# A two-layer graph network on one core: tables padded to 128 rows, finer transfers, and another order of layer 1's step with ScalarE clearing the sum banks

## The chip, the cores and the metric

The kernel runs on one core of one Trainium2 chip. The metric is device time in microseconds, the median of several executions. PE is the matrix engine (TensorE), DVE is VectorE, ACT is ScalarE, POOL is GpSimd, SP is SyncE, which only issues transfers. Each engine works through its own instruction list in order and waits for the others by semaphores.

## What is computed

There are 3125 nodes with 256 numbers each and 50000 edges, sorted by destination (cut from the reference; `H` is 8 heads of 32):

```python
h = jnp.maximum(_layernorm(x, axis=-1), 0.0)
x = x + segment_sum((h @ W)[src] * edge_weight[:, None], dst) + b              # layer 0
h = jnp.maximum(_layernorm(x, axis=-1), 0.0)                                   # layer 1, on h
q, k, v = h @ Wq + bq, h @ Wk + bk, h @ Wv + bv                                # by head
logits = jnp.sum(q[dst] * k[src], axis=-1) / np.sqrt(HD)
ex = jnp.exp(logits - segment_max(logits, dst)[dst])
out = segment_sum(v[src] * (ex / (segment_sum(ex, dst)[dst] + 1e-16)), dst)
y = _layer_norm(h + (out + h @ Wskip + bskip) @ Wo + bo, g1, be1)
x = x + _layer_norm(y + jax.nn.relu(y @ W1 + b1) @ W2 + b2, g2, be2)
```

## The kernel before

**Tiling.** Nodes are cut into `NC` = 25 classes of `PN` = 125, one node per partition. Edges are cut into `T` = 416 tiles of 128, one edge per partition, and the tiles into `C` = 26 chunks of `CT` = 16. Each chunk touches at most three classes, named by the registers loaded from `CUVW`; every tile has a role 0 to 2 that says which of the three its destinations belong to.

**Layer 0** (lines 932 to 1101). GpSimd gathers the rows of `h0_tab` by `src`, one indirect transfer per tile (line 511). PE adds them into per-class sums through one-hot matrices (`sums0`, line 1398). As each class ("slot") is complete it goes through the layer's weight, the normalisation and the matrices of layer 1; SP stores keys and values to `kv_tab`, the residual and the skip part to `ux_tab`, and queries, split into three bf16 parts, to `q_tab` (`store_slot`, line 378). Each of these three is a transfer of 125 rows.

**Layer 1** (lines 516 to 545, 630 to 764 and 1104 to 1708) is a loop of steps `c` from -1 to 30. The order in which the parts of several chunks stand in a step is written out by hand, once for each engine; a part is called with the chunk it works on, so `rows(c - 1, 0)` in step `c` belongs to the chunk before. For one chunk the parts are:

- GpSimd gathers 16 tiles of `kv_tab` (2 KB a row, line 539) into one of two halves of `KV`. From the third chunk on, gather 4k of a chunk waits until `rows(c - 2, k)` has read the tiles that it overwrites. After the fourth gather of a chunk GpSimd does `attention` (line 520) for the class that has just been completed: node sums times the reciprocal that VectorE made in `inverse_sums`.
- SP loads the destination positions (`load_tiles`, 512 KB as one transfer into one of two halves of `LB`), the three classes' queries (`load_queries`, three transfers of 125 rows into one of two halves of `QB`), the run breaks, the residual rows (`load_ux`), and stores the result (`store_out`).
- ScalarE builds the one-hots from them (`node_to_edge`, `edge_to_node`), the exponentials (`exps`, `carry_exp`), and the relus and norms of the closing part.
- PE brings the queries to the edges (`queries`, line 1539, two tiles at a time into bank 0 or 1). VectorE multiplies them with the gathered keys (`products`, line 1111) and sums by head (`logits`, line 1118).
- The maximum over each destination's edges is a scan forward and a scan backward on VectorE over the transposed logits, with PE carrying values between: `logits_across`, `forward_ends`, `to_heads`, `forward_carry`, `forward_starts`, `to_tiles`, `forward`, `backward_ends`, `to_heads`, `backward_carry`, `to_tiles`, `backward`, `max_by_edge`, `minus_max`.
- VectorE scales the gathered values by the exponentials (`rows(c, 0)` to `rows(c, 3)`, line 1222, four tiles each); `denominators` puts the exponentials beside them. PE adds the tiles into three banks, one per class (`sums(c, 0)` to `sums(c, 15)`, line 1605), after `zero_b` has cleared the banks by three matmuls with zeros (line 1593). VectorE adds the banks to the node sums (`adds_b`, line 1235); `rescale` (line 1244) first multiplies the sums of a class carried over from the chunk before, by `factors`, which come from `carry_diff`, `carry_exp`, `carry_diag` and `carry`.
- The closing part for a completed class: `attention`, `attention_across`, `output`, `residual`, `stats1`, `norm1`, `norm_across`, `up`, `relus`, `down`, `stats2`, `norm2`, `store_out`.

On each engine what stands first in the list goes first, so an early wait holds up all that is behind it.

## Time and profile before

| | us |
|---|---|
| Median of three runs | 1339.12 (1336.27 to 1339.72) |
| Profiled execution, its own time | 1335.81 |
| Its span, first to last instruction | 1334.0 |
| PE, DVE, ACT, POOL busy in the span | 1087.9, 889.3, 549.0, 856.2 |
| First gather of `h0_tab` to layer 1's first gather of `kv_tab` | about 46 to 592.31 |
| Layer 1, from that gather to the end | 592.31 to 1334.0 |

The page's averages hide that the stages differ, so the rows further down are taken from stretches: one step of layer 1 (the one whose gathers begin at 923.93), 21 steps of it, and the passage from layer 0 to layer 1. A row of the timeline gives start, duration, engine, line, operation, target and sources, and in brackets how long the engine had been idle and what ended that. A sequence of equal instructions is one row with their count.

### The profile page before, as it was taken

Reading aid. Unit: us, or ns where it says so; the run is one execution under the profiler, and the core shown is the slowest. Engines: PE = TensorE matmul, PEld = TensorE weight load, DVE = VectorE, ACT = ScalarE, POOL = GpSimd, SP = SyncE. Lnnn points to the kernel's source line nnn. Section 1 sums busy time; section 2 is a strip of 40 time slices with the busy share of each in tenths; the row PEclk is TensorE's granted clock in tenths of the full one; section 3 lists DMA queues with packets and bytes.
Section 4 is the critical chain, followed back from the end, with each engine's and each line's share of the span. In section 5 each row is a group of like instructions: output and inputs, shape, how many; then the busy total and the mean of one; then the engine's idle time right before and its main releaser. Section 6 shows DMA issues by size and latency. Waiting matters only on the chain.

```text
span 1334.0 us, 22100 instructions
## 1 busy us (share of the span) xinstructions
PE 1087.9 (82%) x5442; PEld 791.0 (59%) x5442; DVE 889.3 (67%) x2353; ACT 549.0 (41%) x1500; POOL 856.2 (64%) x885
## 2 busy tenths in 40 slices
PE   0269777878878778755779999999999999999996
PEld 0156545555545445423456777777777777777875
DVE  7727454454454454335778888888888889888862
ACT  3101111111111111132646766676667667666752
POOL 2477777777777777727566666666666666666500
PEclk9998779788788887787889999999999999999999
DMA  8363464444444454438766777777777777777500
GB/s 255 112 207 116 143 189 143 142 155 141 143 155 139 146 157 135 149 118 275 222 212 210 222 220 226 222 222 217 216 218 218 220 221 218 215 228 220 173 15 20
DMA packets 104559, 239.20 MB, mean 179 GB/s; under 512 B 18159, under 2 KB 51291, under 8 KB 104442
## 3 DMA queue, kind: packets, MB, share of 16 engines
q0 software_dynamic: 53504, 164.28, 41.3%
q1 hardware_dynamic: 50938, 73.51, 17.3%
q8 instruction: 55, 0.90, 0.3%
q14 instruction: 62, 0.51, 0.1%
HBM read 212.81 MB, written 24.92 MB: 178 GB/s over the span
## 4 chain that ended last, share of the span: by engine, by line
PE 29%; POOL 26%; DMA 17%; issue 15%; DVE 9%; ACT 1%; DVEq 1%; POOLq 0%; SPq 0%; ACTq 0%
POOL gather_region L539 21%; PE ps L1398 13%; DMA gather_region<-h_tab,src_e 11%; DMA gather_region<-kv_tab,src_e 4%; POOL gather_region L511 3%; PE ps L1426 3%; PE ps L1433 3%; PE ps L1605 2%; POOL slot_region L520 2%; PE ps L1664 2%; DVE wide_region L1111 1%; PE ps L1539 1%; DVE node_sums L1235 1%; PE ps L1650 1%; DMA final_region<-q_tab 1%
## 5 line engine op out<-in xcount | busy, mean ns | idle before, releaser
L539 POOL DMA_INDIRECT gather_region<-kv_tab,src_e x416 | 415.6, 999 | 240.4 <-issue 115.4
L511 POOL DMA_INDIRECT gather_region<-h_tab,src_e x416 | 397.7, 956 | 144.5 <-issue 91.1
L1398 PE MATMUL ps<-gather_region,wide_region 128*128 128x256 f32 x832 | 268.9, 472 | 96.5 <-DMA gather_region<-h_tab,src_e 92.5
L1398 PEld LDWEIGHTS ps<-gather_region,wide_region 128*128 128x128 f32 x832 | 187.1, 238 | 170.2 <-issue 142.6
L1605 PE MATMUL ps<-wide_region,slot_region 128*128 128x264 f32 x832 | 262.5, 415 | 6.8 <-issue 5.4
L1539 PE MATMUL ps<-final_region,slot_region 128*128 x1248 | 185.9, 284 | 48.7 <-DMA final_region<-q_tab 26.0
L1111 DVE TENSOR_TENSOR wide_region<-gather_region,ps 128x512 f32<-128x512 f32 x208 | 141.9, 682 | 79.2 <-DMA gather_region<-kv_tab,src_e 44.8
L1539 PEld LDWEIGHTS ps<-final_region,slot_region 128*128 128x128 bf16 x1248 | 123.2, 100 | 109.6 <-issue 69.2
L1605 PEld LDWEIGHTS ps<-wide_region,slot_region 128*128 128x128 f32 x832 | 136.6, 193 | 26.1 <-issue 12.4
L1118 DVE TENSOR_REDUCE logits<-wide_region 128x16 f32<-128x512 f32 x208 | 140.0, 674 | 0.2
L649 ACT ACTIVATE wide_region<-iota_j,loc_e 128x128 f32<-128x128 f32 x416 | 131.9, 393 | 0.1
L1222 DVE TENSOR_TENSOR wide_region<-gather_region,exps 128x1024 f32<-128x1024 f32 x104 | 126.2, 1214 | 0.2 <-ACT exps L681 0.2
L936 DVE TENSOR_SCALAR wide_region<-iota_j,loc_e,w_e 128x128 f32<-128x128 f32 x416 | 111.8, 360 | 0.1
L640 ACT ACTIVATE slot_region<-slot_region 128x512 bf16<-128x512 f32 x104 | 65.5, 630 | 86.7 <-PE ps L1539 84.4
L1650 PE MATMUL ps<-slot_region,w_up 128*128 128x128 f32 x800 | 98.3, 276 | 3.1 <-DVE slot_region L1298 1.8
L973 DVE TENSOR_TENSOR slot_region<-ps,wide_region 128x512 f32<-128x512 f32 x25 | 17.3, 691 | 124.1 <-PE ps L1426 124.1
L1650 PEld LDWEIGHTS ps<-slot_region,w_up 128*128 128x128 f32 x800 | 95.2, 192 | 5.5 <-ACT slot_region L713 2.0
L1664 PE MATMUL ps<-w_down,slot_region 128*128 128x256 f32 x400 | 94.2, 379 | 0.0
L1664 PEld LDWEIGHTS ps<-w_down,slot_region 128*128 128x128 f32 x400 | 74.1, 190 | 9.3
L945 DVE TENSOR_TENSOR gather_region<-ps,gather_region 128x256 f32 x78 | 32.9, 422 | 65.6 <-PE ps L1398 56.9
L636 ACT ACTIVATE slot_region<-final_region,minus_p 128x512 f32<-128x512 bf16 x104 | 74.4, 715 | 3.1 <-issue 2.2
L653 ACT ACTIVATE slot_region<-wide_region 128x512 f32<-128x512 f32 x104 | 65.5, 630 | 5.6 <-PE ps L1605 2.4
(294 smaller groups left out, 1214.8 us busy)
## 6 DMA issues: line engine op xcount, KB each, us to landing
final_region<-q_tab SPq DMA_DIRECT2D x78, 187.5 KB
final_region<-loc_lin SPq DMA_DIRECT2D x26, 512.0 KB, 6.8
gather_region<-h_tab,src_e POOLq DMA_INDIRECT x416, 3.7
gather_region<-kv_tab,src_e POOLq DMA_INDIRECT x416, 4.5
kv_tab<-slot_region SPq DMA_DIRECT2D x25, 250.0 KB
ux_tab<-slot_region SPq DMA_DIRECT2D x25, 250.0 KB
slot_region<-ux_tab SPq DMA_DIRECT2D x25, 250.0 KB
q_tab<-slot_region SPq DMA_DIRECT2D x25, 187.5 KB
```

The costliest lines, as they stand in the source:

```text
L511: pool.indirect_dma_start(G0[:, par * CT + j, :], None, h0_tab, bass.IndirectOffsetOnAxis(src_e[:, t:t + 1], 0)).then_inc(landed[(par * CT ...
L539: pool.indirect_dma_start(KV[:, par * CT + j, :], None, kv_tab, bass.IndirectOffsetOnAxis(src_e[:, t:t + 1], 0)).then_inc(landed[(par * CT ...
L649: last = A_(AB[:, t, :], iota_j[:, :], ACT.Abs, bias=loc_e[:, e:e + 1], scale=-1.0)
L936: last = V.tensor_scalar(A0[:, c % 2, 4 * g + t, :], iota_j[:, :], loc_e[:, e:e + 1], w_e[:, e:e + 1], ALU.is_equal, ALU.mult)
L1111: V.tensor_tensor(PR[:, u % 2], KV[:, par * CT + 2 * u:par * CT + 2 * u + 2, 0:D], bank(u % 2).rearrange("p (t d) -> p t d", d=D), ALU.mul ...
L1118: V.tensor_reduce(L[:, c % 2, 2 * u:2 * u + 2, :], PR[:, u % 2].rearrange("p t (h d) -> p t h d", d=HD), AX.X, ALU.add).then_inc(S["logit_ ...
L1222: V.tensor_tensor(R[:, k, :, :, 0:HD], KV[:, j:j + 4, D:2 * D].rearrange("p t (h d) -> p t h d", d=HD), EX[:, c % 2, 4 * k:4 * k + 4, :].u ...
L1398: mm(one(sums_a(par), r[t]), A0[:, par, j, :], G0[:, par * CT + j, :], start=False, stop=True, skip_group_check=True).then_inc(S["l0_mm"], 1)
L1539: last = mm(bank(u % 2)[:, t * D:(t + 1) * D], OT[:, k % 2, e, :], rows[:, x * D:(x + 1) * D], start=(x == 0), stop=(x == 2))
L1605: mm(one(SUMS_B[:, :, 0:AW], sum_role[t]), A1[:, k % 2, t, :], R[:, k, t].rearrange("p h d -> p (h d)"), start=False, stop=True, skip_grou ...
L1650: last = mm(bank(7)[:, m % 4 * P:(m % 4 + 1) * P], W1[:, b, m * P:(m + 1) * P], N1T[:, b * P:(b + 1) * P], start=(b == 0), stop=(b == 1))
L1664: last = mm(bank(7)[:, 0:D], F1[:, m, :], W2[:, m, :], start=False, stop=(m == FK - 1), skip_group_check=True)
```

## The change

Three things are changed together.

*Tables and transfers.* `q_tab` and `ux_tab` get 128 rows per class, so their stores and loads are of 128 rows; the memsets of `QB` and `UXI` and the semaphore that SP waited for go. `kv_tab` keeps 125 rows per class, but a store of it is split into 112 and 13 rows, and so is the store of the result. `LB` has one buffer in place of two, loaded in four pieces of 128 KB, each as soon as `node_to_edge` has read the piece before. Four semaphores of weights become one.

*The order of layer 1's step* is rewritten on PE, ScalarE, VectorE and SP, and GpSimd's `attention` stands after the second gather of a chunk. The class registers of the additions, of `rescale` and of `inverse_sums` are loaded in one place (`late_classes`).

*Clearing.* `zero_b` is one ScalarE operation over the three banks, after the additions of the chunk before; only chunk 0's banks are still cleared by PE. Some small VectorE operations take another form: `pick_start` becomes one accumulating operation, and `ends` and `c_sel` are made by `tensor_tensor` with a repeated column in place of `tensor_scalar`. ScalarE's own list changes in many places, of which the diff shows the one around `zero_b`: `edge_to_node(., 2)` and `edge_to_node(., 3)` go to the head of the next step, with `norm1_scale`, `norm1` and `deviation2` behind them and ahead of `exps`.

```diff
+    PH = PN - PN % 16
...
-    q_tab = scratch("q_tab", (N, 3 * D), bf16)
-    ux_tab = scratch("ux_tab", (N, 2 * D), f32)
+    q_tab = scratch("q_tab", (NC * P, 3 * D), bf16)
+    ux_tab = scratch("ux_tab", (NC * P, 2 * D), f32)
...
-        LB = carve(FIN, at, [2, CE], bf16)
+        LB = carve(FIN, at, [CE], bf16)
...
-                rows = bass.ds(sp.snap(n * PN), PN)
+                rows = bass.ds(sp.snap(n * PN), PH)
+                padded = bass.ds(sp.snap(n * P), P)
+                rest = bass.ds(sp.snap(n * PN + PH), PN - PH)
                 sp.wait_ge(S["sl_kv"], k + 1)
-                q(kv_tab[rows, :], KVO[0:PN, k % 2, :]).then_inc(kv_st[k % 2], 16)
+                q(kv_tab[rows, :], KVO[0:PH, k % 2, :]).then_inc(kv_st[k % 2], 16)
+                q(kv_tab[rest, :], KVO[PH:PN, k % 2, :]).then_inc(kv_st[k % 2], 16)
                 sp.wait_ge(S["sl_u"], k + 1)
                 sp.wait_ge(S["sl_xb"], k + 1)
-                q(ux_tab[rows, :], UXO[0:PN, k % 2, :]).then_inc(ux_st[k % 2], 16)
+                q(ux_tab[padded, :], UXO[:, k % 2, :]).then_inc(ux_st[k % 2], 16)
                 sp.wait_ge(S["sl_bits"], 2 * (k + 1))
                 sp.wait_ge(S["sl_left"], 2 * (k + 1))
-                q(q_tab[rows, :], Q3[0:PN, k % 2, :]).then_inc(q_st[k % 2], 16)
+                q(q_tab[padded, :], Q3[:, k % 2, :]).then_inc(q_st[k % 2], 16)
...
-            def load_tiles(c):
-                par = c % 2
-                ge(sp, S["ob_ready"], G4 * (c - 1))
-                q(LB[:, par, :], loc_lin[c * CE:(c + 1) * CE].partition_broadcast(P)).then_inc(lb_in[par], 16)
+            def load_tiles(c, k):
+
+                part = slice(4 * P * k, 4 * P * (k + 1))
+                ge(sp, S["ob_ready"], G4 * (c - 1) + k + 1 if c > 0 else 0)
+                q(LB[:, part], loc_lin[c * CE + 4 * P * k:c * CE + 4 * P * (k + 1)].partition_broadcast(P)
+                  ).then_inc(lb_in[k], 16)
...
-                    q(QB[0:PN, par, r, :], q_tab[bass.ds(n * PN, PN), :]).then_inc(qb_in[par], 16)
+                    q(QB[:, par, r, :], q_tab[bass.ds(n * P, P), :]).then_inc(qb_in[par], 16)
...
-                q(out[bass.ds(n * PN, PN), :], OUTB[0:PN, k % 2, :]).then_inc(out_st[k % 2], 16)
+                q(out[bass.ds(n * PN, PH), :], OUTB[0:PH, k % 2, :]).then_inc(out_st[k % 2], 16)
+                q(out[bass.ds(n * PN + PH, PN - PH), :], OUTB[PH:PN, k % 2, :]).then_inc(out_st[k % 2], 16)
...
-            for c in range(2, C + 5):
-                if c < C:
-                    load_tiles(c)
-                    load_queries(c)
-                    load_breaks(c)
-                k = c - 6
+            for c in range(C + 5):
+                if c + 1 < C:
+                    load_tiles(c + 1, 0)
+                if 2 <= c + 1 < C:
+                    load_breaks(c + 1)
+                if c + 1 < C:
+                    load_tiles(c + 1, 1)
+                k = c - 5
                 if 0 <= k < NC:
                     store_out(k)
                     if k + 2 < NC:
                         load_ux(k + 2)
-            sp.wait_ge(out_st[0], 16 * len(range(0, NC, 2)))
-            sp.wait_ge(out_st[1], 16 * len(range(1, NC, 2)))
+                if c + 1 < C:
+                    load_tiles(c + 1, 2)
+                    load_tiles(c + 1, 3)
+                if c + 2 < C:
+                    load_queries(c + 2)
...
-                        if j == 3 and 0 <= c - 4 < NC:
+                        if j == 1:
...
+            def zero_b(c):
+
+                if not 1 <= c < C:
+                    return
+                act.wait_ge(S["ag_added"], 3 * c)
+                A_(SUMS_B[:, :, 0:AW], ones[:, 0:1].unsqueeze(2).to_broadcast([P, 3, AW]), ACT.Copy, scale=0.0
+                   ).then_inc(S["z_ready"], 1)
...
                 relus(c - 4, 0)
-                denominators(c - 1, 1)
-                edge_to_node(c - 1, 0)
-                denominators(c - 1, 2)
-                node_to_edge(c + 1, 1)
+                zero_b(c - 1)
                 factors(c - 1)
-                denominators(c - 1, 3)
                 edge_to_node(c - 1, 1)
...
-                V.memset(QB[:, :, :, :], 0.0).then_inc(S["q_ux_clear"], 1)
...
-                link(V.tensor_tensor(pick[:, k, :], bank(2)[:, at_:at_ + CT], sel_t[:, :], ALU.mult))
-                link(V.tensor_reduce(start[:, k:k + 1], pick[:, k, :], AX.X, ALU.add))
+                link(V.scalar_tensor_tensor(pick[:, k, :], bank(2)[:, at_:at_ + CT], 1.0, sel_t[:, :], ALU.mult, ALU.mult,
+                                            accum_out=start[:, k:k + 1]))
...
+            def add_b(c, r):
+                if not 0 <= c < C:
+                    return
+                if r == 0:
+                    dve.wait_ge(S["ag_done"], CT * (c + 1))
+                    ge(dve, S["scaled"], c + 1)
+                ge(dve, S["ag_added"], 3 * c + r)
+                s_ = one(ACCB, late[r])
+                V.tensor_tensor(s_, SUMS_B[:, r, 0:AW], s_, ALU.add).then_inc(S["ag_added"], 1)
...
             for c in range(-1, C + 5):
+                backward(c - 1)
+                products(c, 2)
+                products(c, 3)
+                logits(c, 2)
                 carry_diff(c - 1)
+                minus_mean(c - 4)
+                minus_max(c - 1)
                 stats2(c - 5)
                 logits(c, 3)
                 products(c, 4)
-                backward(c - 1)
+                norm2(c - 5)
+                rows(c - 1, 0)
                 logits(c, 4)
-                norm2(c - 5)
+                add_b(c - 2, 0)
+                add_b(c - 2, 1)
                 products(c, 5)
-                minus_max(c - 1)
-                rescale(c - 2)
                 products(c, 6)
+                add_b(c - 2, 2)
+                carry_diag(c - 1)
+                inverse_sums(c - 3)
                 logits(c, 5)
-                rows(c - 1, 0)
                 logits(c, 6)
-                carry_diag(c - 1)
                 products(c, 7)
-                adds_b(c - 2)
                 logits(c, 7)
-                inverse_sums(c - 3)
                 rows(c - 1, 1)
+                products(c + 1, 0)
                 forward_ends(c)
-                products(c + 1, 0)
                 rows(c - 1, 2)
                 forward_carry(c)
                 forward_starts(c)
-                products(c + 1, 1)
-                logits(c + 1, 0)
+                rows(c - 1, 3)
+                late_classes(c - 1)
                 forward(c)
                 backward_ends(c)
+                rescale(c - 1)
+                products(c + 1, 1)
                 residual(c - 3)
-                rows(c - 1, 3)
+                backward_carry(c)
+                logits(c + 1, 0)
                 logits(c + 1, 1)
                 stats1(c - 3)
-                products(c + 1, 2)
-                backward_carry(c)
-                logits(c + 1, 2)
-                products(c + 1, 3)
-                minus_mean(c - 3)
...
-            def zero_b(c):
-                if not 0 <= c < C:
-                    return
-                ge(pe, S["ag_added"], 3 * c)
-                for r in range(3):
-                    mm(SUMS_B[:, r, 0:AW], zb[:, 0:P], zb[:, 0:AW], start=True, stop=True, skip_group_check=True)
...
+                    if k == 0:
+
+                        ge(pe, S["z_ready"], c)
+                        if c == 0:
+                            for r in range(3):
+                                mm(SUMS_B[:, r, 0:AW], zb[:, 0:P], zb[:, 0:AW], start=True, stop=True,
+                                   skip_group_check=True)
...
             for c in range(-1, C + 5):
-                sums(c - 2, 3)
-                to_tiles(c - 1, 0)
-                sums(c - 2, 4)
-                queries(c, 3)
-                sums(c - 2, 5)
-                down(c - 5, 0)
-                to_heads(c - 1, 1)
-                sums(c - 2, 6)
-                down(c - 5, 1)
-                queries(c, 4)
-                sums(c - 2, 7)
-                to_tiles(c - 1, 1)
-                sums(c - 2, 8)
-                queries(c, 5)
-                norm_across(c - 4)
-                sums(c - 2, 9)
-                sums(c - 2, 10)
-                max_by_edge(c - 1)
-                queries(c, 6)
-                sums(c - 2, 11)
-                up(c - 4, 0)
-                sums(c - 2, 12)
-                sums(c - 2, 13)
-                sums(c - 2, 14)
                 queries(c, 7)
-                sums(c - 2, 15)
+                queries(c + 1, 0)
                 carry(c - 1)
-                queries(c + 1, 0)
                 up(c - 4, 1)
-                zero_b(c - 1)
+                attention_across(c - 3)
                 logits_across(c)
                 sums(c - 1, 0)
+                sums(c - 1, 1)
+                sums(c - 1, 2)
+                sums(c - 1, 3)
+                to_heads(c, 0)
                 queries(c + 1, 1)
-                sums(c - 1, 1)
-                attention_across(c - 3)
-                to_heads(c, 0)
-                sums(c - 1, 2)
+                sums(c - 1, 4)
+                output(c - 3)
+                to_tiles(c, 0)
+                down(c - 4, 0)
+                to_heads(c, 1)
+                sums(c - 1, 5)
+                sums(c - 1, 6)
+                sums(c - 1, 7)
+                sums(c - 1, 8)
+                to_tiles(c, 1)
                 queries(c + 1, 2)
-                output(c - 3)
+                queries(c + 1, 3)
+                down(c - 4, 1)
+                max_by_edge(c)
+                queries(c + 1, 4)
+                queries(c + 1, 5)
+                sums(c - 1, 9)
+                sums(c - 1, 10)
+                sums(c - 1, 11)
+                norm_across(c - 3)
+                sums(c - 1, 12)
+                sums(c - 1, 13)
+                sums(c - 1, 14)
+                sums(c - 1, 15)
+                queries(c + 1, 6)
+                up(c - 3, 0)
```

The order shows what this does at two places. In its rows `wide_region` holds the products `PR`, the scaled values `R` and the one-hots `AB`, `gather_region` the gathered rows `KV`, `node_sums` the sums `ACCB`, `slot_region` the buffers of the closing part, and `ps` the eight banks that PE writes. The lines are those of each kernel: 1111, 1118, 1213, 1222, 1244 and 1235 before are 1133, 1140, 1235, 1244, 1277 and 1269 after.

VectorE, in a step of the middle, before, up to `rows(c - 1, 0)` (the last row, line 1222):

```order
L1293 SCALAR_TENSOR_TENSOR slot_region<-ps,fmv,g_rows 128x256
L1298 SCALAR_TENSOR_TENSOR slot_region<-slot_region,frs 128x256
L1111 TENSOR_TENSOR wide_region<-gather_region,ps 128x512
L1213 TENSOR_TENSOR logit_minus_max<-logits,ps 128x128
L303 TENSOR_LOAD class_rows
L1244 ISA
L1244 SCALAR_TENSOR_TENSOR node_sums<-fac,node_sums 128x264
L1111 TENSOR_TENSOR wide_region<-gather_region,ps 128x512
L1118 TENSOR_REDUCE logits<-wide_region 128x16
L1222 TENSOR_TENSOR wide_region<-gather_region,exps 128x32x32
```

The same place after; `rows(c - 1, 0)` is the row of line 1244:

```order
L1310 SCALAR_TENSOR_TENSOR fnm<-fmv,frs 128x1
L1235 TENSOR_TENSOR logit_minus_max<-logits,ps 128x128
L1317 BN_STATS fst<-ps 128x6
L1319 BN_AGGR fmv<-fst 128x2
L1140 TENSOR_REDUCE logits<-wide_region 128x16
L1133 TENSOR_TENSOR wide_region<-gather_region,ps 128x512
L1325 SCALAR_TENSOR_TENSOR slot_region<-ps,fmv,g_rows 128x256
L1330 SCALAR_TENSOR_TENSOR slot_region<-slot_region,frs 128x256
L1244 TENSOR_TENSOR wide_region<-gather_region,exps 128x32x32
L1140 TENSOR_REDUCE logits<-wide_region 128x16
L1269 ISA
L1269 TENSOR_TENSOR node_sums<-ps,node_sums 128x264 x2
```

Before, `products(c, 5)` and `products(c, 6)` stand ahead of `rows(c - 1, 0)`, with a logits and `rescale`: seven of the eight products of the next chunk. Now the last of them is `products(c, 4)`, and two of the three additions to the node sums (line 1269) follow soon behind `rows(c - 1, 0)`, without a load of registers.

PE, in the same step, before, from the second half of `up` on (line 1650; 1593 clears the banks, 1552 is `logits_across`, 1605 `sums`, 1539 `queries`):

```order
L1650 MATMUL ps<-slot_region,w_up 128x128 x8
L1593 MATMUL ps<-zeros_b 128x264 x3
L1552 MATMUL ps<-ident,logits 128x128
L1612 TENSOR_LOAD role_row
L1613 ISA
L1605 ISA
L1605 MATMUL ps<-wide_region,slot_region 128x264
L1539 ISA
L1539 MATMUL ps<-final_region,slot_region 128x256
```

The same place after, from `carry` on (1618; 1683 is `up`, 1654 `attention_across`, 1585 `logits_across`, 1638 `sums`):

```order
L1618 MATMUL ps<-c_diag,c_sel 128x8
L1683 MATMUL ps<-slot_region,w_up 128x128 x8
L1654 MATMUL ps<-ident,slot_region 128x128 x2
L1585 MATMUL ps<-ident,logits 128x128
L1645 TENSOR_LOAD role_row
L1646 ISA
L1638 ISA
L1638 MATMUL ps<-wide_region,slot_region 128x264
L1638 ISA
L1638 MATMUL ps<-wide_region,slot_region 128x264
```

The three clearing matmuls stand no longer between `up` and `logits_across`, `attention_across` has moved ahead of it, and four `sums` follow each other where one stood between a clearing and a `queries`.

## Rows read from the trace of the kernel before

**Rows 1.** Stretches: span; busy us (count) of PE, PEld, DVE, ACT, POOL; clock; DMA

```profile
923.93:950.23 26.30, 24.52 (x153) 19.05 (x151) 22.64 (x55) 17.02 (x49) 16.44 (x18) 1.00 0.71 214
688.10:1240.61 552.51, 528.60 (x3231) 409.17 (x3232) 474.85 (x1129) 365.54 (x1037) 366.09 (x358) 0.99 0.72 218
```

**Rows 2.** Page, costliest groups: GpSimd's gathers, busy, mean ns, idle before

```profile
L539 POOL DMA_INDIRECT gather_region<-kv_tab,src_e x416 | 415.6, 999 | 240.4 <-issue 115.4
L511 POOL DMA_INDIRECT gather_region<-h_tab,src_e x416 | 397.7, 956 | 144.5 <-issue 91.1
```

**Rows 3.** Timeline of GpSimd, steps from 923.93 and 950.23

```profile
923.93 0.94 POOL L539 DMA_INDIRECT gather_region<-kv_tab,src_e  x1 [4.93 <-DVE wide_region L1222]
925.18 0.95 POOL L539 DMA_INDIRECT gather_region<-kv_tab,src_e  x1 [0.30 <-issue]
...
950.23 0.94 POOL L539 DMA_INDIRECT gather_region<-kv_tab,src_e  x1 [5.42 <-DVE wide_region L1222]
...
954.93 1.39 POOL L520 TENSOR_TENSOR slot_region<-node_sums,rd 128x256 f32<-128x256 f32 x1
```

**Rows 4.** Timeline of VectorE in the same step

```profile
928.89 0.42 DVE L1124 TENSOR_TENSOR_SCAN f1s<-breaks,ps 128x128 f32<-128x128 f32 x1
...
931.84 0.69 DVE L1111 TENSOR_TENSOR wide_region<-gather_region,ps 128x512 f32<-128x512 f32 x1 [2.25 <-DMA gather_region<-kv_tab,src_e]
...
934.71 0.69 DVE L1111 TENSOR_TENSOR wide_region<-gather_region,ps 128x512 f32<-128x512 f32 x1 [0.25 <-DMA gather_region<-kv_tab,src_e]
...
936.11 0.17 DVE L1159 TENSOR_REDUCE start<-pick 128x1 f32<-128x16 f32 x1
...
947.54 0.68 DVE L1111 TENSOR_TENSOR wide_region<-gather_region,ps 128x512 f32<-128x512 f32 x1
948.14 0.68 DVE L1118 TENSOR_REDUCE logits<-wide_region 128x16 f32<-128x512 f32 x1
948.74 1.22 DVE L1222 TENSOR_TENSOR wide_region<-gather_region,exps 128x1024 f32<-128x1024 f32 x1
...
951.11 0.69 DVE L1111 TENSOR_TENSOR wide_region<-gather_region,ps 128x512 f32<-128x512 f32 x1 [0.44 <-PE ps L1539]
952.26 1.58 DVE L1235 TENSOR_TENSOR node_sums<-ps,node_sums 128x264 f32 x3 [0.46 <-issue]
...
954.54 0.20 DVE L1256 RECIPROCAL rd<-rde 128x8 f32<-128x8 f32 x1
```

**Rows 5.** Timeline of PE in the same step

```profile
928.02 0.51 PE L1593 MATMUL ps<-zeros_b 1*128 1x264 bf16 x3
...
934.41 0.61 PE L1605 MATMUL ps<-wide_region,slot_region 128*128 128x264 f32 x2
...
948.92 1.50 PE L1605 MATMUL ps<-wide_region,slot_region 128*128 128x264 f32 x6
```

**Rows 6.** Landing of `kv_tab` gathers, stretch 923.9 to 934

```profile
DMA to landing us min/median/max: 4.5/5.1/6.9
```

**Rows 7.** Landing of `kv_tab` gathers, stretch 936 to 946

```profile
DMA to landing us min/median/max: 3.5/3.8/4.2
```

**Rows 8.** Timeline of SP: the loads of queries

```profile
925.30 1.26 SPq L413 DMA_DIRECT2D final_region<-q_tab  x3
```

**Rows 9.** Waits of SP: us in total, times, longest

```profile
SPq L406 <- DVE b2s L1124: 418.5, 24, 20.2
```

**Rows 10.** ScalarE's groups by shape, 688 to 1240

```profile
L640 ACT ACTIVATE slot_region<-slot_region 128x512 bf16<-128x512 f32 x84 | 52.9, 630 | 46.2 <-PE ps L1539 44.2
```

**Rows 11.** Chain that ended last, 560 to 720: start, us, what

```profile
589.48 6.13 DMA q_tab<-slot_region
598.11 12.90 DMA final_region<-q_tab
```

**Rows 12.** Timeline of GpSimd at the start of layer 1

```profile
592.31 0.95 POOL L539 DMA_INDIRECT gather_region<-kv_tab,src_e  x1 [21.91 <-DMA kv_tab<-slot_region]
...
638.82 0.94 POOL L539 DMA_INDIRECT gather_region<-kv_tab,src_e  x1 [6.83 <-DVE wide_region L1222]
```

101 lines of the change are left out of this document (52 added, 49 removed).

## Prediction

> **What bounds the kernel now.** I read the stages first. In layer 0 GpSimd issues 416 gathers at 0.956 us each, and the 144.5 us between them is almost all the fixed 0.3 us between two issues [rows 2]: 542 us in which no buffer is late, so this stage runs at GpSimd's own pace and nothing of this change touches that pace. Layer 1 is 26 steps. From the third to the last, GpSimd's first gathers stand at 688.10 and 1240.61, so 21 steps take 552.5 us, 26.31 us each; no engine fills such a step: PE is busy 24.52 of 26.30, VectorE 22.64, ScalarE 17.0, GpSimd 16.4, and PE's granted clock is 1.00, the upper level of 2.4 GHz [rows 1].
>
> What closes the step is a loop through GpSimd and VectorE. GpSimd issues 16 gathers (`kv_tab` rows) and then stands still for 4.93 and 5.42 us until VectorE's `rows(.,0)` (line 1222) frees the buffer of two steps ago [rows 3]. Follow one turn: first gather at 923.93; VectorE starts the products of that pair at 931.84, after waiting 2.25 us for its DMA; then it works without a gap over 0.25 us to the end of `rows(.,0)` at 948.74 + 1.22 = 949.96 [rows 4]; the next first gather stands at 950.23 [rows 3]. That is 7.91 + 18.12 + 0.27 = 26.30 us, the whole step. The second gather was issued at 925.18, so 6.7 us pass until its data can be used.
>
> **The new order on VectorE.** `rows(c-1, 0)` moves from behind `products(c, 6)` to behind `products(c, 4)`. Out of the 18.12 us from the first products to the end of `rows(.,0)` come two products and two logits (0.60 from start to start, as at 947.54, 948.14 and 948.74), one reduction of `pick` at each of two places (0.20 with its hand-over, row 936.11), and the 0.25 us wait; `forward_ends` comes in, 0.70 (the scan at 928.89 and its successor) [rows 4]. So 18.12 - 2.40 - 0.40 - 0.25 + 0.70 = 15.8. The other half, from the end of `rows(.,0)` to the next first products, holds two logits and two products more and `forward_ends` no longer: about 7.3 us, and there the 0.46 us of register loading ahead of the three additions goes [rows 4], since `late_classes` loads them while `rows(.,3)` runs. Two edges of the loop are then left: 7.91 + 15.8 + 0.27 = 24.0 if the gather's landing stays, and VectorE's own 15.8 + 7.3 = 23.1 if it does not hold VectorE up. `tensor_tensor` with a repeated column in place of `tensor_scalar`, and the sum in `pick_start` by an accumulating form, are priced at nothing beyond this; the neighbours of the same shape lie within 0.1 us of what they replace.
>
> **PE.** The three clearing matmuls leave, 0.51 us [rows 5]. The 16 `sums` of a step stand today in 13 runs, 11 of them single; afterwards in 5. A single one takes 0.61, a run of three 1.50, that is 0.50 each: 8 breaks fewer at 0.11 is 0.9 us at best, nothing at worst. PE's work per step goes from 24.5 to between 23.1 and 24.0.
>
> **ScalarE clears the banks.** 3 x 264 columns in one operation, an operation that the trace does not show. A 512-column one takes 0.630 us [rows 10]; scaled to 792 that is 0.97, and not below 0.63; I take 0.9. ScalarE has 9 us of idle time in a step [rows 1], so its sum matters little; its place does: it waits for the last of the three additions of the step before, and behind it stand `factors`, `edge_to_node(.,1)` and the copy of `attention_across`. PE asks for the cleared banks only after the next `queries`, `carry`, `up` and `logits_across`, about 7 us of PE's work after the last `sums` that the additions wait for; additions with the two products between them (2.8) and clearing (0.9) make 3.7. Covered by some 3 us; if that cover were gone the step would grow by up to 0.9.
>
> **GpSimd.** `attention` moves from behind the fourth gather to behind the second. Its input, the reciprocal, was ready at 954.74, 4.8 us after `rows(.,0)` ended, with waits of 0.44 and 0.46 us in it [rows 4]; I expect 3.9 in the new order. GpSimd is at `attention` 2.5 us after `rows(.,0)`, so it will stand about 1.4 us there, queued ahead of 14 gathers. Its step is then 3.9 + 1.7 (attention's 1.4 with the hand-overs [rows 3]) + 14 x 1.28 + 0.3 = 23.8, where 1.28 is 0.999 busy and 0.277 between issues [rows 2].
>
> **Transfers.** Three loads of 125 rows of `q_tab` are issued at 925.30 [rows 8]. The gathers of 923.9 to 934 land in 5.1 us (median), those of 936 to 946 in 3.8 [rows 6, 7]. If the padded loads disturb no longer, up to 1.3 us leave the 7.91; if the width has no part in it, nothing. I take half, which makes the loop 23.4. The Trainium skill ("DMA: Bandwidth & Descriptors", section "Why a DMA increments its semaphore by 16 and not by 1") says that a transfer from SP is dealt to the largest number of engines up to 16 that divides its outer count: 5 for 125 rows, 16 for 128 or 112, 13 for the rest of 13. By that rule the whole 1.3 us would go and the loop would be 22.7; the trace here shows the late landings, not the single engines. SyncE gets four more transfers a step, each some 0.4 us to issue, and spends 418.5 us of the run waiting at one line alone [rows 9], which hides them.
>
> **One step after.** Floors of 23.1 to 24.0 (PE), 23.1 (VectorE), 23.8 (GpSimd), 22.7 to 24.0 (loop). Where four in-order chains are this close, each passes small waits on; I take 24.1, a gain of 2.2 a step and 46 us over 21 steps.
>
> **The start of layer 1.** GpSimd's first gather waits 21.91 us, until 592.31, for the last `kv_tab` store; GpSimd's third batch comes at 638.82, after a wait of 6.83 us for `rows(0, 0)` [rows 12]. In between the last `q_tab` store takes 6.13 us and the first load 12.90 us, until 611.0, on the chain of work that ends last [rows 11]. With a store that lands 2 us earlier and loads in half the time, 32 gathers at 1.25 us from 590.3 end at 630.3, and `rows(0, 0)` now needs only ten gathers of the second batch. Gain 8 us; 3 if the loads stay as long. The two steps up to 688.10 are near GpSimd's pace already and give 3. The memsets that leave VectorE lie beside waits and give nothing. **The tail**, 93.4 us from the last first gather to the end, has no gathers to wait for: 1 us, from -1 to +3.
>
> Sum: 46 + 8 + 3 + 1 = 58. The profiled execution took 1335.81 us and becomes 1278; the median of the runs shown, 1339.12, lies 3.3 above it, so the forecast is 1281.
>
> **Rivals.** *The engines hold each other up.* PE at 23 to 24 and VectorE at 23 wait for each other in turns (`backward` for `to_tiles`, `minus_max` for `max_by_edge`) and the step stays at 25.4: 19 + 8 + 1 gives 1311. For it: PE is busy 93% already. Against it: the new order puts 1 to 3 us of other work between each such pair. *Padding does nothing.* The landings stay and with them a step of 24.4 and a start that gains 3: 40 + 3 + 3 + 1 gives 1292. *The floors are reached.* Step 23.3, 63 + 8 + 4 + 3 gives 1261; for it speaks that the whole landing term may go. *Slower: GpSimd stands at `attention`.* Its step is X + 20.0, with X from the end of `rows(.,0)` to the reciprocal. The additions ahead of the reciprocal wait for PE's sixteenth `sums`; if PE runs late, X grows and all 14 gathers behind move with it, where before the fourth gather hid up to 5 us. At X = 6.3 the step is today's, at 6.9 the other 12 us are used up too; at 7.2 the time is 1339.12 + 19 - 12 = 1346. Against it: X is 3.9 by the rows, and the additions now come two operations later than `rows(.,0)`. *Nothing moves*, if such a wait takes just the gain: 1339.
>
> **How the numbers follow.** Forecast 0.58; padding without effect 0.10; floors 0.10; engines holding each other up 0.13; slower 0.06; no change 0.03. A measurement of this kernel can tell 0.3% from no change, 4 us; the first four are faster by more: 0.91, against 0.03 and 0.06. The forecast's own range, steps of 23.5 to 24.7 with the start between 3 and 8, is 1266 to 1299; to hold 8 in 10 the range takes in the padding rival and most of the third: 1264 to 1312.
>
> **What would show it.** Right: 24 us between first gathers; GpSimd's wait for line 1222's successor under 1 us and a new one of 1 to 2 us for the reciprocal; third batch near 631; landings within 0.5 us of each other through a step; PE without clearing matmuls after the first step. Wrong: PE waiting for ScalarE's clear or for `a1_ready`, VectorE waiting for `max_done` or `tiles_done` over 1 us a step, or a wait for the reciprocal over 3 us.

## The result

The changed kernel takes 1282.53 us (median of four runs, 1277.77 to 1285.35) against 1338.19 us before: a ratio of 0.9571, interval 0.9542 to 0.9599. The forecast was 1281, range 1264 to 1312. The profiled execution took 1280.7 us with a span of 1278.9, so the terms of the sum can be laid beside each other in the two spans (1334.0 and 1278.9, a difference of 55.1):

| term | forecast | measured |
|---|---|---|
| step, from the fifth first gather to the last (21 steps) | 24.1 us | 24.32 us |
| gain of the 21 steps | 46 | 41.8 |
| start of layer 1, to the third batch | 8 | 8.9 |
| the two steps behind it | 3 | 1.9 |
| tail | 1 | 2.4 |
| sum | 58 | 55.1 |

The stretches of the changed kernel that answer to [rows 1] (columns: span; busy us and count of PE, PEld, DVE, ACT, POOL; clock; DMA share; GB/s). One step, 21 steps, the tail:

```profile
919.87:944.33 24.46, 23.93 (x155) 19.66 (x153) 22.62 (x55) 18.28 (x52) 17.33 (x18) 1.00 0.78 236
...
677.26:1187.95 510.69, 498.06 (x3161) 406.99 (x3160) 472.09 (x1130) 380.81 (x1061) 360.11 (x358) 1.00 0.79 237
1187.95:1278.90 90.95, 78.47 (x481) 66.10 (x478) 54.30 (x134) 49.26 (x155) 21.27 (x20) 0.99 0.25 73
```

PE is busy 23.93 of 24.46 us, where it was 24.52 of 26.30. GpSimd no longer stands 5 us ahead of its first gather [rows 3]; its timeline in the same step, and at the start of layer 1 [rows 12]:

```profile
919.87 0.94 POOL L554 DMA_INDIRECT gather_region<-kv_tab,src_e  x1 [0.92 <-DVE wide_region L1244]
921.12 0.95 POOL L554 DMA_INDIRECT gather_region<-kv_tab,src_e  x1 [0.30 <-issue]
923.48 0.62 POOL L535 TENSOR_TENSOR slot_region<-node_sums,rd 128x256 f32<-128x256 f32 x1 [1.42 <-DVE rd L1288]
...
944.32 0.94 POOL L554 DMA_INDIRECT gather_region<-kv_tab,src_e  x1 [0.92 <-DVE wide_region L1244]
```

```profile
588.46 0.94 POOL L554 DMA_INDIRECT gather_region<-kv_tab,src_e  x1 [17.06 <-DMA kv_tab<-slot_region]
...
629.91 0.95 POOL L554 DMA_INDIRECT gather_region<-kv_tab,src_e  x1 [0.30 <-issue]
```

VectorE in that step (line 1244 is `rows`, 1133 `products`, 1288 the reciprocal, 1180 `pick_start`):

```profile
918.39 1.22 DVE L1244 TENSOR_TENSOR wide_region<-gather_region,exps 128x1024 f32<-128x1024 f32 x1
...
923.10 0.20 DVE L1288 RECIPROCAL rd<-rde 128x8 f32<-128x8 f32 x1
...
927.03 0.69 DVE L1133 TENSOR_TENSOR wide_region<-gather_region,ps 128x512 f32<-128x512 f32 x1
...
931.91 0.17 DVE L1180 SCALAR_TENSOR_TENSOR pick<-ps,sel_t 128x16 f32<-128x16 f32 x1 [0.58 <-PE ps L1600]
...
936.74 0.17 DVE L1180 SCALAR_TENSOR_TENSOR pick<-ps,sel_t 128x16 f32<-128x16 f32 x1 [0.27 <-PE ps L1603]
...
942.83 1.22 DVE L1244 TENSOR_TENSOR wide_region<-gather_region,exps 128x1024 f32<-128x1024 f32 x1
```

Read the loop as before: first gather 919.87, first products 927.03, end of `rows(.,0)` 942.83 + 1.22 = 944.05, next first gather 944.32. The first products no longer wait for a transfer. They have little to spare, though. The gathers 0 and 1 issued from 944.3 land 5.2 to 5.6 us after their issue:

```profile
DMA to landing us min/median/max: 5.2/5.4/5.6
```

Gather 1 is issued at 945.57 and so lands by about 951.2; the products that need it start at 951.27. The experiments show how much hangs on that spare time of some tenths of a microsecond.

### The profile page after: what moved, and what is told of

Read it like the earlier page. It is cut to its first block, busy times and chain, and to the rows that moved or that the text cites. A ratio compares the mean times of both kernels' runs of the same rounds, so it can differ in the third digit from the quotient of the medians.

```text
span 1278.9 us, 22172 instructions
## 1 busy us (share of the span) xinstructions
PE 1059.5 (83%) x5367; PEld 790.0 (62%) x5367; DVE 882.7 (69%) x2351; ACT 566.2 (44%) x1525; POOL 856.9 (67%) x885
## 4 chain that ended last, share of the span: by engine, by line
PE 64%; DMA 14%; POOL 8%; DVE 5%; issue 5%; ACT 2%; SPq 0%; DVEq 0%; ACTq 0%
PE ps L1638 16%; DMA gather_region<-h_tab,src_e 12%; PE ps L1433 11%; PE ps L1572 10%; PE ps L1683 7%; PE ps L1697 7%; POOL gather_region L524 5%; POOL gather_region L554 3%; PE ps L1461 2%; PE ps L1468 2%; PE ps L1662 2%; PE ps L1694 1%; DMA wide_region<-in_L_gnn_Wq 1%; DVE wide_region L960 1%; PE ps L1423 1%
## 5 line engine op out<-in xcount | busy, mean ns | idle before, releaser
L554 POOL DMA_INDIRECT gather_region<-kv_tab,src_e x416 | 432.5, 1040 | 164.0 <-issue 106.7
L1433 PEld LDWEIGHTS ps<-gather_region,wide_region 128*128 128x128 f32 x832 | 184.2, 235 | 171.8 <-issue 145.2
L1638 PE MATMUL ps<-wide_region,slot_region 128*128 128x264 f32 x832 | 219.0, 403 | 3.9 <-issue 2.8
L1572 PE MATMUL ps<-final_region,slot_region 128*128 x1248 | 174.8, 283 | 28.8 <-DMA final_region<-q_tab 13.1
L1638 PEld LDWEIGHTS ps<-wide_region,slot_region 128*128 128x128 f32 x832 | 152.4, 195 | 32.6 <-issue 10.4
L1133 DVE TENSOR_TENSOR wide_region<-gather_region,ps 128x512 f32<-128x512 f32 x208 | 138.9, 681 | 21.8 <-PE ps L1572 14.0
L1140 DVE TENSOR_REDUCE logits<-wide_region 128x16 f32<-128x512 f32 x208 | 134.4, 666 | 0.9
L668 ACT ACTIVATE slot_region<-wide_region 128x512 f32<-128x512 f32 x104 | 65.6, 630 | 41.5 <-PE ps L1638 39.0
L744 ACT ACTIVATE slot_region<-ps,b_new 128x128 f32<-128x128 f32 x200 | 56.8, 370 | 50.6 <-PE ps L1683 50.6
```

What stands on the lines that cost most here:

```text
L554: pool.indirect_dma_start(KV[:, par * CT + j, :], None, kv_tab, bass.IndirectOffsetOnAxis(src_e[:, t:t + 1], 0)).then_inc(landed[(par * CT ...
L1133: V.tensor_tensor(PR[:, u % 2], KV[:, par * CT + 2 * u:par * CT + 2 * u + 2, 0:D], bank(u % 2).rearrange("p (t d) -> p t d", d=D), ALU.mul ...
L1140: V.tensor_reduce(L[:, c % 2, 2 * u:2 * u + 2, :], PR[:, u % 2].rearrange("p t (h d) -> p t h d", d=HD), AX.X, ALU.add).then_inc(S["logit_ ...
L1433: mm(one(sums_a(par), r[t]), A0[:, par, j, :], G0[:, par * CT + j, :], start=False, stop=True, skip_group_check=True).then_inc(S["l0_mm"], 1)
L1572: last = mm(bank(u % 2)[:, t * D:(t + 1) * D], OT[:, k % 2, e, :], rows[:, x * D:(x + 1) * D], start=(x == 0), stop=(x == 2))
L1638: mm(one(SUMS_B[:, :, 0:AW], sum_role[t]), A1[:, k % 2, t, :], R[:, k, t].rearrange("p h d -> p (h d)"), start=False, stop=True, skip_grou ...
```

## Experiments

### Padding alone, order alone

`pad_only` is the kernel before with this alone (and the same for `ux_tab` and the result; the memsets go):

```diff
-                q(kv_tab[rows, :], KVO[0:PN, k % 2, :])
+                q(kv_tab[rows, :], KVO[0:PH, k % 2, :])
+                q(kv_tab[rest, :], KVO[PH:PN, k % 2, :])
-                    q(QB[0:PN, par, r, :], q_tab[bass.ds(n * PN, PN), :])
+                    q(QB[:, par, r, :], q_tab[bass.ds(n * P, P), :])
```

> The kernel before with the padding and the split stores alone: q_tab and ux_tab with 128 rows a class, their stores and loads of 128 rows, kv_tab and the result stored as 112 and 13 rows, no memsets of QB and UXI; the order of the step, PE's clearing and the 512 KB load of LB stay. Theory of the prediction (the order carries the gain, the padding only shortens the landings): the gathers early in a step land in 4.4 us or less in place of 5.1, the step goes from 26.31 to between 25.0 and 26.0, layer 1 starts 4 to 6 us earlier, 1310 to 1325 us. Rival, the padding carries it: a step under 24.8 and a time under 1300. Rival, padding does nothing to the step: 26.2 to 26.4 and 1331 to 1335.

`order_only` is the changed kernel with the reverse of that edit.

> The changed kernel with transfers of 125 rows again (q_tab, ux_tab, kv_tab and the result in one piece each, memsets back); the new order, ScalarE's clearing and the LB pieces stay. Theory of the prediction: the step is 24.3 to 24.7 (PE is busy 98% of it and the first products have about 0.6 us to spare for later landings), the start is given back, 5 us: 1286 to 1298. Rival, the padding carries it: a step over 25.5 and a time over 1315.

| | us | ratio to before | step | third batch |
|---|---|---|---|---|
| before | 1338.48 | | 26.31 | 638.8 |
| `pad_only` | 1310.34 | 0.9801 (0.9764 to 0.9839) | 25.41 | 635.8 |
| `order_only` | 1330.62 | 0.9945 (0.9922 to 0.9967) | 25.78 | 649.8 |
| changed kernel | 1282.53 | 0.9571 (0.9542 to 0.9599) | 24.32 | 629.9 |

For `pad_only` the theory's step and time held (the start came 3 us earlier, not 4 to 6), and so did its landings: eight gathers from 942.58 on land in a median of 4.2 us, where it was 5.1 [rows 6].

```profile
DMA to landing us min/median/max: 3.5/4.2/5.2
```

For `order_only` the theory misses. The rival's step and time came (over 25.5 and over 1315), but what the rival says, that the padding carries the gain, does not hold beside `pad_only`, which has half of it. The padding alone is worth 28 us and the order alone 8, but together they give 56: 20 us belong to neither. The step of `order_only` is over 1 us longer than the theory's 24.3 to 24.7, and its start is 11 us later than before, where the theory only gave back 5. Waits of `order_only` (waiting engine and line, what for, us in total, times, longest): the steady steps, then the start, then GpSimd's third batch.

```profile
DVE wide_region L1133 <- DMA gather_region<-kv_tab,src_e: 23.2, 17, 3.3
```

```profile
PE ps L1572 <- DMA final_region<-q_tab: 24.3, 1, 24.3
...
ACT slot_region L649 <- DMA final_region<-loc_lin: 15.2, 1, 15.2
```

```profile
649.84 0.94 POOL L552 DMA_INDIRECT gather_region<-kv_tab,src_e  x1 [16.98 <-DVE wide_region L1244]
```

In most steps the products wait for a gather again, up to 3.3 us; 14 of the 21 steps are 25.2 to 29.9 us long, the other seven 24.3 to 24.6. At the start ScalarE waits 15.2 us for the pieces of `LB`: with one buffer the second chunk's positions are loaded now, issued behind the queries and `ux_tab`, where before both chunks' were there since layer 0.

The wait alone does not make a step of 29.9 us. In that step, from 1028.99, gathers 0 and 1 land after 5.3 and 8.9 us and VectorE's first products stand 3.27 us. PE, which needs the `forward_ends` behind them, stands 2.58 us, and then its granted clock is 0.50 in place of 1.00 (1.2 in place of 2.4 GHz) for over 6 us. A pair of `sums` there takes 1.24 us (0.71 in the changed kernel), and VectorE waits 2.29 us for PE where it waits 0.58 in the changed kernel's step:

```profile
DMA to landing us min/median/max: 5.3/7.1/8.9
```

```profile
1039.29 0.69 DVE L1133 TENSOR_TENSOR wide_region<-gather_region,ps 128x512 f32<-128x512 f32 x1 [3.27 <-DMA gather_region<-kv_tab,src_e]
...
1045.88 0.17 DVE L1180 SCALAR_TENSOR_TENSOR pick<-ps,sel_t 128x16 f32<-128x16 f32 x1 [2.29 <-PE ps L1600]
```

```profile
1040.58 0.22 PE L1591 MATMUL ps<-ends,sel_h 128*8 128x16 f32 x2 [2.58 <-DVE ends L1157]
...
1042.36 1.24 PE L1638 MATMUL ps<-wide_region,slot_region 128*128 128x264 f32 x2
```

```profile
1028.99:1058.91 29.92, 26.93 (x155) 21.55 (x154) 22.71 (x55) 18.27 (x52) 16.09 (x18) 0.89 0.66 196
1040.60:1047.00 6.40, 6.29 (x22) 4.42 (x23) 3.93 (x10) 3.86 (x12) 4.46 (x5) 0.50 0.81 247
```

So a late gather can cost twice, by the wait and by a slower PE behind it: 3.27 and the 1.71 more for PE are 5.0 of the 5.6 us by which this step is too long. Behind the first of the 21 steps, the four longest of `order_only` (28.1 to 29.9 us) and the two longest of the kernel before (27.7 and 27.8 us) have a mean clock of 0.89 to 0.94; all others of both, and all of the changed kernel, have 1.00. VectorE's waits for line 1600 in 21 steps, `order_only` and the changed kernel, put the price at some 0.3 us a step (an estimate, 5.6 us in 21):

```profile
DVE pick L1180 <- PE ps L1600: 18.0, 21, 2.3
```

```profile
DVE pick L1180 <- PE ps L1600: 12.4, 21, 0.7
```

How the 125 rows are dealt out can be counted. Beside the data the trace holds packets of 4 bytes on the queue of SyncE's transfers, 57 in the step of [rows 1] and 173 in the changed kernel's. 57 is 5 for each of five 125-row transfers (three loads of queries, `ux_tab`, the result) and 16 each for `LB` and the run breaks; 173 is 16 for each of ten transfers and 13 for the 13 rows. These are the numbers of engines, 5, 16 and 13, in the rule of the Trainium skill ("DMA: Bandwidth & Descriptors", section "Why a DMA increments its semaphore by 16 and not by 1") that the prediction quoted; the trace agrees with it.

### Which of the transfers matters

`q_125` and `ux_out_125` are the changed kernel with 125 rows in one place each; the first two chunks keep 128, so that the start is untouched.

```diff
-                    q(QB[:, par, r, :], q_tab[bass.ds(n * P, P), :])
+                    q(QB[0:rows, par, r, :], q_tab[bass.ds(n * P, rows), :])      # q_125
-                q(UXI[:, k % 2, :], ux_tab[bass.ds(n * P, P), :])
+                q(UXI[0:rows, k % 2, :], ux_tab[bass.ds(n * P, rows), :])         # ux_out_125, and the result in one piece
```

> The changed kernel with the loads of q_tab of 125 rows from the third chunk on (the first two chunks' stay at 128, so that the start is as in the changed kernel). Counted by the marks of 4 bytes that end a transfer, a 125-row transfer runs on 5 DMA engines and a 128-row one on 16. Theory: only gathers 0 and 1 of a chunk have little to spare (0.6 us), and these loads are issued 4.4 us behind gather 0, too late to hold them: step 24.3 to 24.6 in place of 24.32, 1281 to 1289 us. Rival, the 576 KB of queries are what holds the landings wherever they are issued: a step over 25.

> The changed kernel with the load of ux_tab of 125 rows (from the third on) and the result stored in one piece of 125 rows. These two are issued 1.2 us ahead of gather 0 and 0.5 us behind it. Theory: they hold gathers 0 and 1, which have 0.6 us to spare: step 24.7 to 25.5, 1291 to 1310 us. Rival, 375 KB are too little to be felt: a step under 24.5.

`q_125`: step 24.35, 1283.44 us. `ux_out_125`: step 25.57, 1308.59 us (ratio to before 0.9783, 0.9735 to 0.9830). The first theory held in `q_125`; in `ux_out_125` it held in the time, and the step is just over its upper edge of 25.5. The loads of queries do hold gathers up: in `q_125` the gathers 2 and 3 issued from 901.58, beside the loads, land after up to 7.0 us (changed kernel, same place, 948.6: up to 5.2). But VectorE wants these only at 933.65 in the step from 919.87, so nobody waits. In `ux_out_125` gathers 0 and 1 issued from 829.9 land after 5.9 and 7.5 us and the first products stand 1.85 us:

```profile
DMA to landing us min/median/max: 5.8/6.4/7.0
```

```profile
DMA to landing us min/median/max: 5.9/6.7/7.5
```

VectorE's waits for gathers in 21 steps, `q_125` and `ux_out_125`:

```profile
DVE wide_region L1134 <- DMA gather_region<-kv_tab,src_e: 1.6, 6, 0.5
```

```profile
DVE wide_region L1133 <- DMA gather_region<-kv_tab,src_e: 20.3, 15, 2.8
```

What differs is which gathers they stand beside. (The two small transfers issued later at 125 rows were not tried.) SyncE's timeline in the changed kernel around gather 0 (919.87): the result, `ux_tab`, two pieces of `LB`, and 4.4 us behind gather 0 the queries. (Before, the queries came 1.4 us behind it [rows 8].)

```profile
918.65 0.35 SPq L449 DMA_DIRECT2D out_x<-slot_region  x1
919.19 0.38 SPq L450 DMA_DIRECT2D out_x<-slot_region  x1
920.35 0.38 SPq L444 DMA_DIRECT2D slot_region<-ux_tab  x1
920.78 0.90 SPq L406 DMA_DIRECT2D final_region<-loc_lin  x2
924.23 1.40 SPq L419 DMA_DIRECT2D final_region<-q_tab  x3
```

So the two small 125-row transfers together explain 1.25 of the 1.46 us by which `order_only`'s step is longer. Here too the four longest steps of the 21 (27.7 to 28.2 us) have a mean clock of 0.94, and VectorE's wait for line 1600 is 17.1 us in place of 12.4: some 0.2 of the 1.25 us (an estimate).

`lb_whole` does the same for the size of a transfer:

```diff
-                    load_tiles(c + 1, 2)
-                    load_tiles(c + 1, 3)
+                    load_tiles(c + 2)          # 512 KB, two buffers; pieces 0 and 1 likewise gone
```

> The changed kernel with LB in two buffers again, each chunk's 512 KB of destination positions loaded in one transfer, two chunks ahead, at the place where the third and fourth piece stand, and the first two chunks' loaded in layer 0. Theory, the spare time of gathers 0 and 1 (0.6 us) is what transfers issued beside them take: the 512 KB are issued 1.6 us behind gather 0, the step is 24.6 to 25.4, 1288 to 1306 us. Rival, a transfer of 128 rows on all 16 engines holds no gather for long, whatever its size: a step under 24.5, 1276 to 1286 us.

Step 24.61, 1291.53 us (0.9639, 0.9619 to 0.9660): the lower edge of what the theory expected. VectorE's waits for gathers are 6.8 us in 21 steps against 0.6 in the changed kernel. So the finer loads of `LB` are worth about 0.3 us a step. Size and place are not told apart by this: the 512 KB are issued 1.1 us behind gather 0 (952.27 behind 951.19), where the changed kernel issues two pieces, 256 KB.

### The order: `rows_late`

```diff
-                rows(c - 1, 0)
                 logits(c, 4)
                 add_b(c - 2, 0)
                 add_b(c - 2, 1)
                 products(c, 5)
                 products(c, 6)
+                rows(c - 1, 0)
```

> The changed kernel with one move undone in part: rows(c-1, 0) stands behind products(c, 6) again, behind two of the additions, 2.8 us later in VectorE's list. Theory of the prediction (the loop from rows through the gather and its landing to the first products closes the step as soon as it is longer than PE): the first products have 0.6 us to spare, so the step grows by about 2, to 26.0 to 26.8, and the time to 1322 to 1345. Rival, the loop no longer matters since PE is the bound: a step under 24.6, under 1290.

1370.98 us, 2.6% slower than the kernel before (1.0259, 1.0220 to 1.0298), step 28.23. The direction is the theory's, the size was not: 3.9 us a step for 2.8 of delay. The waits of VectorE and of PE tell why:

```profile
DVE wide_region L1133 <- DMA gather_region<-kv_tab,src_e: 48.3, 21, 3.5
DVE node_sums L1269 <- PE ps L1638: 25.5, 20, 2.1
```

```profile
PE ps L1591 <- DVE ends L1157: 34.7, 20, 2.9
```

The first products come 2.3 us late (48.3 in 21); PE, which needs what VectorE does next, stands 1.7 and finishes its sixteenth `sums` late; the additions, which now stand ahead of `rows(.,0)`, wait 1.3 for it; and GpSimd's next gathers wait for `rows(.,0)`. 2.3 and 1.3 make 3.6 of the 3.9. The rest fits the slower PE again: the seven longest steps (28.9 to 31.0 us) have a clock of 0.94 or 0.89, and VectorE's wait for line 1600 is 1.0 us a step against 0.6. This is a second loop, through PE, that the right order keeps shut. In the changed kernel VectorE waits for the sixteenth sum 1.8 us in 21 steps.

### Clearing and `attention`

`pe_clear` puts the three clearing matmuls back, ahead of the first sums:

```diff
-                        ge(pe, S["z_ready"], c)
-                        if c == 0:
-                            for r in range(3):
+                        ge(pe, S["ag_added"], 3 * c)
+                        for r in range(3):
```

> The changed kernel with the banks cleared by PE's three matmuls ahead of the first sums of every chunk, and without ScalarE's operation. If PE is what bounds the new step, the 0.51 us of the matmuls come back in whole: a step of 24.7 to 24.9 in place of 24.31, 1291 to 1297 us. If GpSimd or VectorE bounds it, PE's extra work hides: under 24.4, 1281 to 1285.

1289.76 us (0.9657, 0.9621 to 0.9692), step 24.60: between the two theories. PE's busy time in the 21 steps rose from 498.06 to 506.12, 0.38 a step, and the step by 0.28.

```profile
677.23:1193.74 516.51, 506.12 (x3225) 412.07 (x3224) 473.81 (x1130) 366.06 (x1040) 346.29 (x357) 1.00 0.78 235
```

`att_4th` moves `attention` back behind the fourth gather (`j == 3` for `j == 1`).

> The changed kernel with GpSimd's attention behind the fourth gather again. Theory, PE bounds the step and asks for attention in attention_across at 926.5 in a step from 919.87: attention would end near 926.9 there, so PE stands 0.4 to 0.8 us and the step is 24.6 to 25.1, 1289 to 1302 us. Rival, GpSimd standing at attention (1.4 us a step) is what bounds the step: 24.2 or less, 1276 to 1282.

1289.66 us, step 24.68. The size is the theory's, the cause it named is not: PE waited for `attention` 0.6 us in all. What is seen is the first products waiting for gathers again, 5.6 us in ten of the 21 steps, 0.27 a step of the 0.36. With `attention` between the second and the third gather, the first two have 3 us without others behind them; whether this is the reason was not tried by itself.

```profile
DVE wide_region L1133 <- DMA gather_region<-kv_tab,src_e: 5.6, 10, 0.9
```

### What bounds the new step

`role_ahead` loads PE's role registers for two groups earlier (a second set of registers, loaded a few matmuls ahead); `dve_plus` adds an operation to VectorE that nobody needs.

```diff
+                load_ahead(1, c - 1, 4)          # role_ahead: behind sums(c - 1, 1)
+                load_ahead(0, c + 2, 0)          # and behind sums(c - 1, 14)
+                    V.tensor_scalar(REG2[:, 5888:6400], W1[:, 0, 0:512], 1.0, None, ALU.mult)   # dve_plus
```

> The changed kernel with two loads of PE's role registers moved ahead: that for the first queries of a chunk in front of the last sums two places earlier, that for the second group of sums in front of the third sum. In the changed kernel PE is busy 23.9 of 24.46 us of a step, and its two idle stretches, 0.23 and 0.30 us, stand right behind these two loads. Theory, PE bounds the step and these two stretches are its sequencer's: step 23.7 to 24.0, 1267 to 1276 us. Rival, VectorE or the loop through the gathers is as tight as PE: step 24.2 or more, 1279 to 1284.

> The changed kernel with one more VectorE operation in each step behind rows(c-1, 0), 512 columns from memory to memory, 0.4 to 0.7 us, that nobody waits for. Theory, PE bounds the step and VectorE has 1.8 us of idle time in it: the step grows by 0 to 0.2, 1282 to 1289 us. Rival, VectorE is in the loop that closes the step: it grows by the whole length, 24.7 to 25.0, 1292 to 1300.

PE's idle stretches in the changed kernel, as its timeline shows them:

```profile
923.48 0.90 PE L1572 MATMUL ps<-final_region,slot_region 128*128 x6 [0.23 <-issue]
...
929.98 0.71 PE L1638 MATMUL ps<-wide_region,slot_region 128*128 128x264 f32 x2 [0.30 <-issue]
```

`role_ahead` took 1278.61 us (0.9557, 0.9515 to 0.9600; not to be told from the changed kernel), step 24.19: the first theory's 0.5 us did not come, and the numbers lie at the lower edge of the rival's. The two stretches are gone (the first stood in all 21 steps, 5.8 us in sum, the second in five of them), but PE stands elsewhere, twice for VectorE's logits (one of them shown), and in 13 steps for a shorter time ahead of the first `sums`: its idle time in 21 steps is 507.9 - 496.0 = 11.9 us, where it was 12.6. VectorE stands for gathers:

```profile
926.04 0.33 PE L1585 MATMUL ps<-ident,logits 128*128 128x128 f32 x1 [0.64 <-DVE logits L1140]
```

```profile
DVE wide_region L1133 <- DMA gather_region<-kv_tab,src_e: 7.5, 12, 1.1
```

`dve_plus` took 1284.67 us, step 24.60, 0.28 more for an operation of 0.42 us, 0.33 from its start to that of the next. So neither theory is whole: 0.38 us on PE or 0.42 us on VectorE both cost 0.28. The two lists are equally long within a few tenths: of the 24.46 us from 919.87, VectorE waits 0.58 and 0.27 for PE, and PE stands 0.23 and 0.30. What the added pieces meet differs. In `pe_clear` PE's own stops ahead of `sums` shrink from 2.3 to 0.4 us in 21 steps, 0.09 a step, and 0.09 and 0.28 make the 0.38. In `dve_plus` VectorE's waits for PE stay as they were (12.5 and 5.1 us, before 12.4 and 5.1), and the first products wait 3.5 us for gathers in place of 0.6: part of its 0.28 comes through the landings.

```profile
L1250 DVE TENSOR_SCALAR wide_region<-w_up 128x512 f32<-128x512 f32 x20 | 8.3, 417 | 0.0
```

If landing and PE hold it together, both have to be eased at once. `sp_late` moves the store of the result and the load of `ux_tab` behind the loads of queries, `both_late` does that in `role_ahead`:

```diff
-                k = c - 5
-                if 0 <= k < NC:
-                    store_out(k)
-                    if k + 2 < NC:
-                        load_ux(k + 2)
                 if c + 1 < C:
                     load_tiles(c + 1, 2)
                     load_tiles(c + 1, 3)
                 if c + 2 < C:
                     load_queries(c + 2)
+                k = c - 5
+                if 0 <= k < NC:
+                    store_out(k)
+                    if k + 2 < NC:
+                        load_ux(k + 2)
```

> The changed kernel with SyncE's store of the result and its load of ux_tab behind the loads of queries in a step, so that they are issued some 5 us later, behind gathers 0 and 1 and not beside them. Theory, PE bounds the step of the changed kernel and the landings have 0.6 us to spare: gathers 0 and 1 land in under 4 us in place of 4.2 and 4.5, and the step stays at 24.2 to 24.4, 1278 to 1285 us. Rival, the landings bound it still: a step under 24.1 and under 1277.

> The last one and role_ahead together: PE's two idle stretches go, and the first gathers land sooner. Theory (role_ahead lost its gain to the loop through the landing, where the first products waited 7.5 us in twelve of its steps): step 23.7 to 24.0 in place of 24.19 in role_ahead, 1266 to 1275 us. Rival, VectorE's own list is as long: step 24.1 or more, 1276 to 1281.

`sp_late`: 1280.26 us, step 24.28, no gain by itself, as expected; its trace shows no landing for the first two gathers. (The expectation's 4.2 and 4.5 us are too low for the changed kernel: where its trace shows them, gathers 0 and 1 land after medians of 5.1 and 5.4 us.) `both_late`: 1274.08 us, five runs between 1273.13 and 1274.96, ratio to before 0.9502 (0.9475 to 0.9529), step 23.97. All five lie below the changed kernel's four (1277.77 to 1285.35): it beats both kernels, by what its theory expected. Gathers 0 and 1 issued from 940.2 land after 3.9 to 4.3 us, and VectorE waits for gathers 2.0 us in the 21 steps:

```profile
DMA to landing us min/median/max: 3.9/4.1/4.3
```

```profile
677.07:1180.41 503.34, 495.32 (x3154) 407.35 (x3155) 469.86 (x1127) 379.26 (x1059) 378.67 (x358) 0.99 0.80 241
```

## Why the prediction was right, and where it was not

**The total and most terms held.** Forecast 1281, measured 1282.5; step 24.1 and 24.32; third batch near 631 and 629.91; GpSimd's wait for `rows` 0.92 us, its new wait for the reciprocal 1.42 us (forecast 1.4; the reciprocal ends 3.69 us behind `rows(.,0)`, forecast 3.9). ScalarE's clearing takes 0.85 us (taken as 0.9) and PE never waits for it:

```profile
923.64 0.85 ACT L696 ACTIVATE ps<-ones 128x792 f32<-128x792 f32 x1
```

PE is busy 23.7 us a step on average, inside 23.1 to 24.0. The padding's share, half of 1.3 us, is near the 0.9 that `pad_only` gained. VectorE's list from the end of `rows(.,0)` to the next first products is 927.03 - 919.61 = 7.42 us (forecast 7.3). The slower rival, GpSimd standing at `attention`, did not come: X is 3.69, far from 6.9.

**The step that failed is the division between order and padding.** The prediction costed the order at a loop of 24.0 "if the gather's landing stays", gave the padding half of 1.3 us on top, and so priced the rival without padding at a step of 24.4 and 1292 us. `order_only` measured 25.78 and 1330.62. Two things were wrong in it. The landing was carried over as a median of one place in the old step, while the order moves every transfer of SyncE against the gathers: in `order_only` gathers 0 and 1 meet the load of `ux_tab` and the store of the result. And a median was used where the loop is closed by the latest landing, with a few tenths to spare: single late gathers lengthen whole steps by 1 to 5.6 us, the longest of them with PE at the lower clock, a cost that stood nowhere in the sum. The transfers blamed were the loads of queries. Where they now stand they cost 0.03 us a step (`q_125`); what they cost in the old order, 1.4 us behind gather 0, no run tells apart from the other padded transfers.

**The start was right in sum and incomplete in reason.** 8.9 us were gained (forecast 8), 3.9 of them because the first gather comes earlier (forecast 2). But `order_only` is 11 us later there than the kernel before, with ScalarE's 15.2 us for the second chunk's positions, which one buffer of `LB` lets SP load only now. This price was not in the sum. With padded transfers it is gone: from the first gather to the third batch the changed kernel takes 41.5 us, and `lb_whole`, with two buffers, 41.2. Two buffers with 125-row transfers were not tried.

**The loop's 15.8 us** from the first products to the end of `rows(.,0)` became 17.02. VectorE's waits for PE, 0.58 and 0.27, are 0.85 of the difference; the prediction's list of subtractions held no waits. It was covered by the allowance for four close chains (24.1 for floors up to 24.0), and small waits passed on between such chains are what `pe_clear`, `dve_plus` and `role_ahead` showed.

**Landings** are not even through the step, as the prediction wanted them for being right: 5.2 to 5.6 us for gathers 0 and 1 from 944.3, medians of about 4 and 3.6 for gathers 6 and 7. The padding cut them (`pad_only`), the order then put the result and `ux_tab` beside gathers 0 and 1. A loop of 22.7, with the whole 1.3 us gone, did not come: PE and VectorE close the step at 24.3, and a transfer of 128 rows still delays gathers, as `lb_whole` shows. The Trainium skill's rule (same page and section) told the dealing out rightly; the time worked out from it was not reached.

## What to carry to other kernels

Two edits that meet in one loop need not add up, so try them apart and together: here 28 and 8 us made 56. When an order is rewritten, look at what each queue now issues beside the transfers with the least time to spare, and judge by the latest landing, not the median. Read the granted clock of the longest steps: a wait can slow what follows it. When two engines' lists are equally long, a saving on one alone brings little; ease what both wait for.
